# Feed-forward of a transformer layer: weight sums of the down units behind the reads of two products, a wait for each sum, norms at the end of a unit, the last store in three parts

### Which function is being tuned?

```
x = x + attention(layernorm(x))              # x: (4, 4096, 2048), 16 heads, 4 KV heads, rotary, causal
h = layernorm(x)                             # mean and variance over 2048
gate = einsum('bsd,hd->bsh', h, w_gate)      # w_gate, w_up: (8192, 2048)
up   = einsum('bsd,hd->bsh', h, w_up)
out  = x + einsum('bsh,dh->bsd', silu(gate) * up, w_down)   # w_down: (2048, 8192)
```

### What was edited?

VectorE signals each of the three weight sums, so `v_sc` counts three a unit, and TensorE waits for each where the product needs it; product 3 waits for the read weights alone. In down units the sums of the next unit are made behind the addition that follows product 5. In the last down unit of the first half the last token sums stand there too, ahead of them. Norm steps stand at the end of their unit. The last output store is split, its upper column half going after `v_x`.

```diff
@@ weight_sums (VectorE)
-            v_chain.mark(e.tensor_tensor(A(s, 0, [[3072, 128], [1024, 2], [1, 1024]]), A(w, 0, two), A(w, 1024, two),
-                                         ALU.add))
-            e.tensor_tensor(s[:, 2048:3072], w[:, 0:1024], w[:, 3072:4096], ALU.add)
-            e.wait_ge(v_ch, v_chain.n)
+            e.tensor_tensor(A(s, 0, [[3072, 128], [1024, 2], [1, 1024]]), A(w, 0, two), A(w, 1024, two),
+                            ALU.add).then_inc(v_sc, 1)
+            e.tensor_tensor(s[:, 2048:3072], w[:, 0:1024], w[:, 3072:4096], ALU.add).then_inc(v_sc, 1)
+            e.wait_ge(v_sc, 3 * k + 1)
             mid = A(w, 1024, [[4096, 128], [1024, 2], [1, 1024]])
             e.tensor_tensor(mid, mid, A(w, 3072, [[4096, 128], [-3072, 2], [1, 1024]]),
                             ALU.subtract).then_inc(v_sc, 1)
@@ feed_forward_tensor
             for k, (b, g, kind, i) in enumerate(funits):
-                e.wait_ge(v_sc, k + 1)
+                e.wait_ge(d_rw[k % NRAW], 32 * (k // NRAW + 1))
...
                 if k >= 2:
                     e.wait_ge(v_c, k - 1)
+                e.wait_ge(v_sc, 3 * k + 1)
                 if late:
                     product(k, 2, 0, 7)
                     e.wait_ge(v_m2, k - 1)
+                    e.wait_ge(v_sc, 3 * k + 2)
                     product(k, 1, 0, 7)
...
                     product(k, 2)
                     if k >= 2:
                         e.wait_ge(v_m2, k - 1)
+                    e.wait_ge(v_sc, 3 * k + 2)
                     product(k, 1)
...
+                e.wait_ge(v_sc, 3 * k + 3)
                 e.wait_ge(a_sn, 3 * k + 3)
                 product(k, 6)
@@ feed_forward_vector
-                if k + 1 < NF:
+                if k + 1 < NF and kind != "D":
                     weight_sums(e, k + 1)
...
-                    if 6 <= j < 10:
-                        normal(g, j - 6)
                 at = DOWN.index(i) if kind == "D" and b == 0 and g == NG - 1 else None
-                if at == 7:
-                    e.wait_ge(d_xl[3], 16)
-                    token_sums(e, 7, 1)
...
                     tt(f[:, 1024:1536], bank(x + 1), f[:, 1024:1536], ALU.add).then_inc(v_f21, 1)
                     e.wait_ge(t_p, 7 * k + 5)
                     tt(f[:, 512:1024], bank(x), f[:, 512:1024], ALU.add)
+                    if at == 7:
+                        e.wait_ge(d_xl[3], 16)
+                        token_sums(e, 7, 1)
+                    if k + 1 < NF:
+                        weight_sums(e, k + 1)
                     e.wait_ge(p_c, k + 1)
                     tt(mc[:, :], mc[:, :], bank(x), ALU.subtract).then_inc(v_x, 1)
...
+                if b == 0 and kind != "D" and 6 <= 2 * i + (kind == "U") < 10:
+                    normal(g, 2 * i + (kind == "U") - 6)
@@ feed_forward_sync
                         if g == NG - 1 and b and at == DK // 2 - 1:
+                            e.wait_ge(v_x, kd + at + 1)
+                            e.dma_start(out=out[b, 2 * i, :, 512:1024],
+                                        in_=sums(i)[:, 512:1024]).then_inc(d_rt[i], 16)
                             e.wait_ge(v_m2, kd + at + 1)
                             e.dma_start(out=out[b, 2 * i + 1, :, :],
                                         in_=sums(i)[:, 1024:2048]).then_inc(d_rt[i], 16)
                             e.wait_ge(v_c, kd + at + 1)
-                            e.dma_start(out=out[b, 2 * i, :, :],
-                                        in_=sums(i)[:, 0:1024]).then_inc(d_rt[i], 16)
+                            e.dma_start(out=out[b, 2 * i, :, 0:512],
+                                        in_=sums(i)[:, 0:512]).then_inc(d_rt[i], 16)
                             continue
...
             for i in range(4):
-                e.wait_ge(d_rt[i], 64)
+                e.wait_ge(d_rt[i], 80 if i == DOWN[-1] else 64)
```

### What does the profiler show before the change?

The page is one execution under the profiler, slowest core; times in us unless marked ns, Lnnn a source line. Parts: engine busy times, 40 slices in busy tenths (PEclk is TensorE's granted clock), DMA queues, the critical chain, the costliest instruction groups (busy, mean ns, idle before and its releaser), DMA issues.

```text
span 3716.5 us, 56416 instructions; the slowest of 8 cores (3702.6 to 3716.5 us)
## 1 busy us (share of the span) xinstructions
PE 3642.9 (98%) x18396; PEld 1638.5 (44%) x18396; DVE 2190.3 (59%) x2938; ACT 1374.1 (37%) x1860; POOL 1186.5 (32%) x1222
## 2 busy tenths in 40 slices
PE   7899999999999999999999999999999999999999
PEld 3344444444443444444444444444444444444444
DVE  4676646352422547656756755866665665665665
ACT  3367566666788713213213212211221221221221
POOL 3133013111300013353343344344344334334334
PEclk9999999999999999999999999999999999999999
DMA  9135944651531276575566566578567567557557
GB/s 160 35 52 110 233 81 88 163 108 28 101 94 46 70 195 141 102 171 98 102 151 122 102 151 122 101 170 217 91 118 143 91 108 153 91 98 165 90 89 184
DMA packets 167255, 440.02 MB, mean 118 GB/s; under 512 B 15040, under 2 KB 35648, under 8 KB 166720
## 3 DMA queue, kind: packets, MB, share of 16 engines
q0 software_dynamic: 96032, 297.83, 46.9%
q1 hardware_dynamic: 70944, 138.57, 11.0%
HBM read 637.67 MB, written 71.30 MB: 191 GB/s over the span
## 4 chain that ended last, share of the span: by engine, by line
PE 92%; DVE 2%; issue 2%; DMA 2%; ACT 2%; POOL 0%; DVEq 0%; ACTq 0%; POOLq 0%; SPq 0%
PE ps L1999 61%; PE ps L1414 16%; PE ps L1425 6%; PE ps L1466 6%; PE ps L1479 2%; DMA xa<-xg 1%; ACT probs L1519 1%; DMA scr_o<-op 1%; PE ps L1443 0%; PE ps L1372 0%; DMA raw<-wg 0%; PE ps L1486 0%; PE ps L1502 0%; ACT lnq L2076 0%; DVE qy L1732 0%
## 5 line engine op out<-in xcount | busy, mean ns | idle before, releaser
L1519 ACT ACTIVATE probs<-ps 128x1024 bf16<-128x1024 f32 (+1 forms) x576 | 539.7, 949 | 257.8 <-PE ps L1425 247.0
L2084 ACT ACTIVATE m<-ps 128x512 f32<-128x512 f32 x192 | 114.6, 597 | 1098.9 <-PE ps L1999 1098.8
L1999 PE MATMUL ps<-xa,raw 128*128 128x512 bf16 x2048 | 484.8, 380 | 0.0
L1999 PE MATMUL ps<-xa,scomb 128*128 128x512 bf16 x2048 | 483.8, 379 | 0.0
L1999 PE MATMUL ps<-gt,raw 128*128 128x512 bf16 x2048 | 468.1, 381 | 6.1 <-DVE fr L2220 3.4
L1999 PE MATMUL ps<-xt,raw 128*128 128x512 bf16 x2048 | 463.8, 379 | 2.2 <-DVE gt L2192 2.2
L1961 POOL TENSOR_TENSOR m<-m,m 128x512 f32<-128x512 f32 x192 | 273.4, 1424 | 523.9 <-ACT m L2095 523.9
L1999 PE MATMUL ps<-gt,scomb 128*128 128x512 bf16 x1536 | 352.4, 379 | 0.0
L1425 PE MATMUL ps<-qy,kT 128*128 128x512 bf16 (+7 forms) x1280 | 323.2, 342 | 8.4 <-ACT probs L1519 7.3
L1466 PE MATMUL ps<-probs,vT 128*128 128x512 bf16 (+7 forms) x1280 | 322.4, 342 | 5.4 <-DVE probs L1617 2.5
L1999 PEld LDWEIGHTS ps<-gt,raw 128*128 128x128 bf16 x2048 | 201.0, 98 | 251.0 <-issue 12.0
(11 more groups left out here) (194 smaller groups left out, 4386.5 us busy)
## 6 DMA issues: line engine op xcount, KB each, us to landing
raw<-wg POOLq DMA_DIRECT2D x128, 512.0 KB, 7.3
raw<-wu POOLq DMA_DIRECT2D x128, 512.0 KB, 7.0
raw<-wd POOLq DMA_DIRECT2D x128, 512.0 KB, 8.6
fs<-scr_o SPq DMA_DIRECT2D x64, 512.0 KB, 11.4
ring<-wq POOLq DMA_DIRECT2D x48, 512.0 KB, 5.4
ring<-scr_wo POOLq DMA_DIRECT2D x48, 512.0 KB, 5.7
scr_o<-fs SPq DMA_DIRECT2D x48, 512.0 KB, 10.8
op<-xo SPq DMA_DIRECT2D x64, 256.0 KB, 7.3
```

The costliest lines, as they stand in the source:

```text
L1519: e.activation(probs[t][:, 0:st.ncol], ps[:, (k % 2) * 1024:(k % 2) * 1024 + st.ncol], AF.Exp, scale=SCALE).then_inc(a_ex, 1)
L1999: mm = e.matmul(bank(x), weights(k, m, i), moving(kind, m, i), start=m in (1, 2, 3) and i == 0, stop=i == 7, skip_group_check=m > 3)
L2084: e.activation(m3[:, :], bank(x), AF.Copy).then_inc(a_sn, 1)
```

### What were the times without the change?

| | |
|---|---|
| time, median of 3 | 3717.98 us (3717.37 to 3720.57) |
| profiled execution, its own time | 3718.09 us |
| span of the profiled core (2, the slowest) | 3716.5 us |
| span of cores 1, 2, 4, 7 | 3714.4, 3716.5, 3715.9, 3715.5 us |
| span of cores 0, 3, 5, 6 | 3702.6, 3704.5, 3706.1, 3705.5 us |
| TensorE busy | 3642.9 us (98%) |
| VectorE, ScalarE, GpSimd busy | 2190.3, 1374.1, 1186.5 us (59, 37, 32%) |
| start of the feed-forward's matmuls on core 2 | 1391.0 us |

### What was expected?

TensorE was taken to set the feed-forward's time, with only its gaps to win. On the slow cores 13.4 + 0.8 - 2.5 = 11.7 us would go, giving 3706 us, range 3701 to 3713.

### What happened to the run time?

The edit hardly moved the run time (-0.19%).

| | before | changed |
|---|---|---|
| median of all 20 runs | 3720.74 us | 3713.46 us |
| median of the undisturbed runs (14 and 15) | 3718.96 us | 3713.22 us |
| ratio of the undisturbed runs, 95% interval | 1 | 0.9981 (0.9974 to 0.9989) |
| spans of the eight cores, profiled execution | 3702.6 to 3716.5 us | 3699.2 to 3711.3 us |

The change took about 7 us off the time. The forecast was 3706 us, 12 us under the 3718 us of the first three runs of the kernel before, with a range of 3701 to 3713; the measured median is 0.5 us above that range. The profile of the changed kernel is of core 5, its slowest. First the page's lines that answer to rows 1 (busy time, mean ns of one, idle time before them, what ended it).

A forecast was written before the change was run, and what follows sets the result against it.

The forecast's parts named there:

- these gaps with the slow matmuls behind them: Feed-forward, slow cores: 6.1 us in down units, 2.2 in an up unit, 3 x 1.7 of slow matmuls; 13.4 us removed.
- level with the others: Whole chip: 11.7 us off the slow cores brings them level with cores such as 0, whose span is 14 us shorter.
- What was counted as given back: Last down unit of the first half: sums before the m2 bank's emptying delay the next unit; 2.5 us, once, every core.
- The slow matmuls: Behind each long feed-forward gap, sixteen matmuls take 5.30 us, elsewhere 3.62; about 1.7 us more per gap, three times.
- The last store: End of the kernel: the last store moves half as much, 3.2 us from issue to end before; 0.8 us gained.
- The way to no gain that was named: Ordinary down units and up unit five: delayed v_m2, late norm store, two or three 3 us gaps; 3719 us; within 0.2%: 0.09.

The follow-up runs named there:

- the one move tried here: Changed kernel with all four second-half token loads issued at the start of the last down phase, not two; ratio 1.0002 against the kernel before.

### Why the prediction missed by 7 us

**The main cause of the gain** (a ratio of 0.9981, some 7 us) is that VectorE empties TensorE's bank before it stands for late weights, and no longer after. Before, VectorE took the next unit's weight sums first in its queue and stood for weights that landed late; the addition that empties the bank of product seven lay behind them, and TensorE stood some 6.1 us in the down units and 2.0 to 2.2 us in one up unit on each of four slow cores. The prediction said that the new order removes these gaps with the slow matmuls behind them, 13.4 us in all. The slow cores' feed-forward went from 2338.2 to 2341.6 us down to a floor of 2327.6, which is 10.6 to 14.0 us. That step was right, and so was its cause for the down units: with most of the first half's output stores left out of the kernel before, one of its two long gaps went although VectorE's order was the same. With the sums' new place alone, norms and last store as before, the down units' gaps are gone on all cores but for one late fetch, and a gap of 1.1 to 2.4 us in the up unit stays on six of eight. With the norms moved too, none of the eight has it.

**The step that failed.** The prediction took 11.7 us off the slowest core and so brought the slow cores "level with the others", as if the spans that four cores already had were the level at which the whole chip would end. The undisturbed medians moved by 5.7 us, the mean by 7. (About 1 us of the miss is the base: 3718.0 us from three runs, 3719.0 from fourteen.) The time is the slowest of eight cores, and it has two more parts. First, in 14 of 15 undisturbed runs at least one core, another from run to run, still spans over 3707 us, while the median core is at about 3704. In the profiled run it is core 5, with 8.4 us in three gaps and the slow matmuls behind them: a token tile 24.6 us on its way, itself asked for late behind a slow output store, and a later output store that took 25.0 us, in a stretch where its DMA engines are busy 96% of the time and move 221 GB/s. With the output stores of the first half cut to an eighth, all eight cores ran at the floor and the time was 3711.6 us, 6.2 us under the changed kernel on the same chip (4.8 by the means). So some 5 to 6 of the 11.7 us that were forecast came back as late transfers at the slowest core. (That kernel lay 11.9 us under the kernel before, but not all of that is the order's: the same cut of the stores alone took 7 us off the kernel before.) Second, the attention ends at different times: with no gap left at all, one core began the feed-forward at 1380.2 us and the others at 1370.3 to 1376.6, and that core alone spanned 3711.6 us, where the others spanned 3701.9 to 3708.1.

Ranks show it better than the maximum. Mean spans over the undisturbed runs of one chip (20, 7 and 8 runs), the eight cores of each run sorted; the last row has the first half's output stores cut to an eighth:

| | fastest | 2 | 3 | 4 | 5 | 6 | 7 | slowest |
|---|---|---|---|---|---|---|---|---|
| before | 3705.1 | 3706.8 | 3709.0 | 3711.1 | 3716.5 | 3718.3 | 3720.3 | 3722.1 |
| changed | 3701.2 | 3702.8 | 3704.2 | 3706.0 | 3707.7 | 3709.2 | 3712.0 | 3714.6 |
| changed, small stores | 3700.4 | 3702.2 | 3703.1 | 3704.3 | 3705.1 | 3706.5 | 3707.4 | 3709.8 |

The fifth core gained 8.8 us and the slowest 7.5; with small stores 11.4 and 12.3.

**What was counted as given back.** The prediction took 2.5 us, once on every core, for token sums and weight sums that now stand between the additions and the emptying of the m2 bank. The emptying of that bank delays TensorE on no core, and the sums are short in this place, 3.3 us for three. That term was in the sum with the wrong cause: what was given back came from transfers.

**The slow matmuls.** The prediction priced them at 1.7 us behind each of three long gaps, which was too even. On the core with 14.0 us above the floor 8.3 us were waits, which leaves 5.7 us; on another 2.3 us are left after the same gaps. About 0.6 us of either is no slow matmul: the view shows each of the four gaps 0.16 us too short. The granted clock (PEclk) for 2440 to 2575 us on core 1 is 0.97 before and 1.00 changed; the columns are the busy time and number of instructions of PE, PEld, DVE, ACT and POOL, then PEclk, DMA share and GB/s:

```profile
2440.00:2575.00 135.00, 128.73 (x582) 57.36 (x581) 87.96 (x114) 20.26 (x34) 64.72 (x57) 0.97 0.89 214
```

```profile
2440.00:2575.00 135.00, 135.00 (x628) 61.16 (x626) 92.28 (x121) 24.65 (x42) 63.03 (x62) 1.00 0.97 233
```

In the changed kernel, on core 5, eight matmuls after a gap of 2.62 us take 3.38 us and otherwise 1.89, about what 1.2 GHz makes of 2.4, and the granted clock of those 5 us is 0.66. The Trainium skill, "TensorE: Matmul & The Clock Gate", section "What's actually happening", says that the throttled clock is the default and that activity releases it. The trace agrees in the two levels.

**The last store.** Splitting it was counted as 0.8 us; from its issue to the end of the span it is 2.7 us in place of 3.2, so 0.5. With the store as before and only the sums' place changed it takes 3.2 to 3.4 us.

**The way to no gain that was named,** sums that delay the m2 bank in every down unit and a late store of the norms, did not occur: neither wait stands in any of the changed kernel's traces.

What stays open is whether the late token tiles and stores come from the change. In the profiled run of the kernel before, TensorE waits for none of them. Its token tiles were as long on their way, 15.4 to 21.1 us by the medians of its cores (16.1 to 21.7 changed), but its stores from `fs` took 12.4 to 17.3 us, where the changed kernel's took 10.9 to 18.1 and 25.4 on core 5. Its gaps, up to 11 us with the slow matmuls, also gave these transfers more time; the first output store also leaves 2 us later now (15.6 us after the first token load, on core 0, where it was 13.6). No run settles it.

### What carries over to other kernels?

Put work that waits for a transfer behind the work that frees a buffer for the busy engine, and give the consumer one wait per piece: here the order earned 10.6 to 14.0 us on the slow cores, and with one wait for all pieces the same order made the kernel 60.8 us longer than it was before. When the time is that of the slowest of eight cores, sum the gaps core by core and ask what makes the next core late once the first cause is gone. In a stretch where the DMA engines are the short supply, expect that moving a transfer earlier moves the wait to another one, as it did in the one move tried here; less traffic removed it.

### What did the runs show that was not expected?

With one wait for all three sums TensorE had 63 gaps, 52 of them of about 0.8 us, and none of those was followed by a slow matmul. Of the nine gaps of 1.9 to 2.6 us two were, with eight matmuls in 2.59 us and not in 1.89; after a gap of 2.17 us in another place they ran at full speed. In the kernel before with most of the first half's stores left out, a gap of 2.83 us was followed by 16 matmuls in 5.30 us on one core and in 3.61 us on another of the same run. The same gap thus costs some 3.0 or 4.7 us, with the 0.16 us that the view hides. The quick one, on core 3:

```profile
2470.05 3.61 PE L1999 MATMUL ps<-gt,raw 128*128 128x512 bf16 x16 [2.83 <-DVE fr L2220]
```

The span of a core without any gap in its feed-forward still varies by 10 us with the end of its attention part (first matmul at 1370.3 to 1380.2 us in one execution), which is more than the whole effect of this change on the time.
